# Experts in two lists: tiles that three routed batches fill come first, and the last batch is routed among them

### What does this kernel compute?

```python
q, k, v = jnp.split(x @ w_attn + b_attn, 3, axis=-1)      # 16 heads of 16, rotary on q and k
scores = jnp.where(causal, jnp.einsum('bhtd,bhsd->bhts', q, k), -jnp.inf)
attn = softmax(scores) * E ** (-0.5)
x = layernorm(x + (attn @ v) @ w_proj + b_proj)

probs = softmax(x @ router_w.T)                           # 2048 rows, 8 experts
top_w, top_i = top_k(probs, 2)
top_w = top_w / sum(top_w)
for e in range(8):
    h = silu(x @ ws[e, :512].T) * (x @ ws[e, 512:].T)
    out = out + combine[:, e:e + 1] * (h @ w2s[e].T)
x = layernorm(x + out)
```

### Which lines change?

The expert tiles stand in two lists. The first holds 17 tiles (`NEARLY`), which are full of slots that the first three batches have filled; its table is made in the first drain step, from counts of three batches. The second holds the other 22 and has its own table. Routing, scatter and table of the last batch stand in the loop over tiles: the transposes of its normalised rows in tile 0, logits in tile 1, ranks in tile 3, scatters in tiles 4 to 7, the second table in tiles 5 to 9.

Of the 32 units of the weight split, eight are done in batch 3 with the low part on GpSimd (two instructions in place of one), 14 in the drain steps instead of seven, and ten behind attention instead of 25. The squares are summed in batches 1 and 2 instead of 2 and 3, and the scale is made at the start of batch 3. All hardware loops over batches and tiles are written out. The last projections and transposes take two banks of the accumulator memory (`TB`) instead of six, and the statistics of the last layer norm lie in the buffer of the keys.

```diff
+NEARLY = ((B - 1) * T * TOPK - NX * (P - 1) + P - 1) // P
+NLATE = NTILES - NEARLY
+NPOOL = 8
...
-        SPLIT_AT = {(0, 7): 0, (0, 9): 1, (1, 1): 2, (1, 3): 3, (1, 5): 4, (1, 7): 5, (1, 9): 6}
-
-        ACT_SPLITS = (7, 11), (11, 17), (17, 19), (19, NUNIT)
-        DVE_SPLITS = (7, 15), (15, 16), (16, 17), (17, 19), (19, NUNIT)
+
+
+        END_GATE_AT, END_RANKS_AT, END_COUNT_AT = (0, 5), (0, 6), (0, 9)
+        END_ROUTE_AT = {(0, 2): (0, 1), (0, 3): (2, 3), (0, 4): (4, 5), (0, 6): (6, 7), (0, 7): (8, 9), (0, 8): (10,)}
+
+
+        POOL_SPLIT_AT = {(0, 5): 0, (0, 9): 1, (1, 1): 2, (1, 9): 3, (2, 1): 4, (2, 9): 5, (3, 1): 6, (3, 9): 7}
+        SPLIT_AT = {(0, 1): 8, (0, 3): 9, (0, 5): 10, (0, 7): 11, (0, 8): 12, (0, 9): 13,
+                    (1, 1): 14, (1, 2): 15, (1, 3): 16, (1, 5): 17, (1, 6): 18, (1, 7): 19, (1, 8): 20, (1, 9): 21}
+        ACT_SPLITS = (22, 26), (26, NUNIT)
+        DVE_SPLITS = (22, 28), (28, 30), (30, NUNIT)
...
+            def weights_low(u):
+                pool.wait_ge(s["hi"], u + 1)
+                link(pool.tensor_scalar(WLO[:, :], W1[:, SPARE + u * UNIT:SPARE + (u + 1) * UNIT], SW[:, :], None, ALU.mult))
+                pool.tensor_tensor(w1h[:, (2 * u + 1) * UNIT:(2 * u + 2) * UNIT], WLO[:, :], w1h[:, 2 * u * UNIT:(2 * u + 1) * UNIT],
+                                   ALU.subtract).then_inc(s["lop"], 1)
+                pool.wait_ge(s["lop"], u + 1)
...
-            with pool.Fori(2, B) as b:
-                t.enter(b - 2, 4 * NG + 2 + 1)
+            for b in range(2, B):
                 for k in range(NG):
+                    if (b, k) == (B - 1, 0):
+                        scales()
                     step(b, k)
-                t.leave(B - 2)
-
-            pool.wait_ge(s["f2"], 1)
-            pool.tensor_tensor(ROOT[0][:, :], F2[1][:, :], MHALF[:, :], ALU.pow)
-            pool.tensor_tensor(ROOT[1][:, :], F2[1][:, :], HALF[:, :], ALU.pow).then_inc(s["root"], 1)
-            pool.wait_ge(s["root"], 1)
-            pool.tensor_scalar(SW[:, :], ROOT[0][:, :], WSCALE, None, ALU.mult).then_inc(s["sc"], 1)
-            pool.tensor_scalar(CW[:, :], ROOT[1][:, :], 1.0 / (WSCALE * XSCALE), None, ALU.mult).then_inc(s["sc"], 1)
-            for k in range(2):
-                step(B, k, tails=False)
+                    if b == B - 1:
+                        for u in range(2 * k, 2 * k + 2):
+                            weights_low(u)
+
+            step(B, 0, False, False)
+            for part in range(2):
+                scatter(B - 2, part)
+            residual(B - 1)
+
+            def gather(j):
+
+                q = j % TRIO
+                pool.wait_ge(s_idx[q], nth(j))
+                if j >= TRIO:
+                    pool.wait_ge(f["xt"], j - TRIO + 1)
+                rows = x1_dram[0:(B - 1) * T, :] if j < NEARLY else x1_dram
+                pool.indirect_dma_start(XG[q], None, rows, bass.IndirectOffsetOnAxis(ap=IDXA[:, j, 0:1], axis=0)).then_inc(s_g[q], 16)
+
+            def add_result(j):
+
+                pool.wait_ge(f["ys"], j + 1)
+                if j:
+                    pool.wait_ge(s_acc, j * 16)
+                pool.indirect_dma_start(acc_dram, bass.IndirectOffsetOnAxis(ap=IDXA[:, j, 0:1], axis=0), YS[j % TRIO], None,
+                                        compute_op=ALU.add).then_inc(s_acc, 16)
+
+            pool.wait_ge(s_x1w, 32 * (B - 1))
+            pool.wait_ge(s_zero, 2 * 16)
+            pool.wait_ge(s["pv"], 3 * NU)
+            for j in range(TRIO):
+                gather(j)
             for h in range(2):
                 inverse_std(B - 1, h)
-            for part in range(2):
-                scatter(B - 1, part)
+            for j in range(NTILES):
+                if j + TRIO == NEARLY:
+                    pool.wait_ge(s_x1w, 32 * B)
+                if j + TRIO < NTILES:
+                    gather(j + TRIO)
+                if j:
+                    add_result(j - 1)
+                if j == 4:
+                    pairs(B - 1)
+                if 4 <= j < 8:
+                    scatter_rows(j - 4)
+            add_result(NTILES - 1)
...
-                c = (b - 2) * NX + i
+                c = (b - 1) * NX + i
                 if i == 0:
-                    settle(act, s_w1, (b - 1) * 64)
+                    settle(act, s_w1, b * 64)
...
-                    if u >= 2:
-                        act.wait_ge(s["lo"], u - 1)
+                    if 2 <= u <= NPOOL + 1:
+                        act.wait_ge(s["lop"], u - 1)
+                    elif u >= 2:
+                        act.wait_ge(s["lo"], u - 1 - NPOOL)
...
+                    if b in (1, 2) and n in SQUARES_AT:
                         squares(b, 2 * k + SQUARES_AT[n])
+                    if b == B - 1 and (k, n) in POOL_SPLIT_AT:
+                        weights_high((POOL_SPLIT_AT[k, n], POOL_SPLIT_AT[k, n] + 1))
...
+            columns(0)
+            for j in range(NTILES):
+                if j + 1 < NTILES:
+                    columns(j + 1)
+                silu(j)
+                if j:
+                    result(j - 1)
+                if j == 0:
+                    for h in range(2):
+                        x1_columns(B - 1, h, TB[h])
+                    x1_high(B - 1)
+                elif j == 1:
+                    store_x1(B - 1)
+                elif j == 2:
+                    gate_exp(B - 1)
+            result(NTILES - 1)
...
+            def early_table():
+                dve.wait_ge(s["cnt"], 1)
+                link(dve.tensor_copy(NF[:, :], bank[0][:, 0:NX]))
+                link(dve.tensor_tensor(GE[:, :, 1:16], NF[:, :].unsqueeze(2).broadcast_to([P, NX, 15]),
+                                       thr16[:, 1:16].unsqueeze(1).broadcast_to([P, NX, 15]), ALU.is_ge))
+                link(dve.tensor_reduce(FT[:, :], GE[:, :, 1:16], AX.X, ALU.add))
+                link(dve.tensor_tensor(G8[:, :, :], tri8.rearrange("p (a b) -> p a b", a=NX),
+                                       FT[:, :].unsqueeze(1).broadcast_to([P, NX, NX]), ALU.mult))
+                link(dve.tensor_reduce(CT[:, :], G8[:, :, :], AX.X, ALU.add))
+                places(0, NEARLY)
+                link(dve.tensor_tensor(GP[:, 0:NEARLY, :], GJ[:, 0:NEARLY, :], FT[0:1, :].unsqueeze(1).broadcast_to([1, NEARLY, NX]), ALU.mult))
+                link(dve.tensor_reduce(PJ[:, 0:NEARLY], GP[:, 0:NEARLY, :], AX.X, ALU.add))
+                link(dve.tensor_tensor(PJ[:, 0:NEARLY], jidx[0:1, 0:NEARLY], PJ[:, 0:NEARLY], ALU.subtract))
+                link(dve.tensor_scalar(PJ[:, 0:NEARLY], PJ[:, 0:NEARLY], float(P), None, ALU.mult))
+                entries(0, NEARLY)
+
+                link(dve.tensor_tensor(TAKEN[:, :], FT[:, :], CT[:, :], ALU.subtract))
+                link(dve.tensor_scalar(TAKEN[:, :], TAKEN[:, :], float(NEARLY), 0.0, ALU.add, ALU.max))
+                link(dve.tensor_tensor(TAKEN[:, :], TAKEN[:, :], FT[:, :], ALU.min))
+                dve.tensor_tensor(STEPS[:, 0:NX - 1], TAKEN[:, 1:NX], TAKEN[:, 0:NX - 1], ALU.subtract)
+                link(dve.tensor_scalar(STEPS[:, NX - 1:NX], TAKEN[:, NX - 1:NX], -1.0, None, ALU.mult))
+
+            def places(first, count):
+
+                link(dve.tensor_tensor(GJ[:, 0:count, :], CT[0:1, :].unsqueeze(1).broadcast_to([1, count, NX]),
+                                       jidx[0:1, 0:count].unsqueeze(2).broadcast_to([1, count, NX]), ALU.is_le))
+                link(dve.tensor_reduce(EJ[:, 0:count], GJ[:, 0:count, :], AX.X, ALU.add))
+
+            def entries(first, count):
+
+                link(dve.scalar_tensor_tensor(RJ[:, 0:count], EJ[:, 0:count], float(REGION), PJ[:, 0:count], ALU.mult, ALU.add))
+                link(dve.tensor_copy(TAB[:, 0, first:first + count], RJ[:, 0:count]))
+                dve.tensor_scalar(TAB[:, 1, first:first + count], EJ[:, 0:count], float(NX - 1), None, ALU.min).then_inc(s["tab"], 1)
+
+            def late_table(part):
+
+                if part == 0:
+                    dve.wait_ge(s["cnt"], 2)
+                    link(dve.tensor_copy(NF[:, :], MISC[:, 0:NX]))
+                    link(dve.tensor_tensor(GE[:, :, :], NF[:, :].unsqueeze(2).broadcast_to([P, NX, 16]),
+                                           thr16.unsqueeze(1).broadcast_to([P, NX, 16]), ALU.is_gt))
+                    link(dve.tensor_reduce(NT[:, :], GE[:, :, :], AX.X, ALU.add))
+                elif part == 1:
+                    link(dve.tensor_tensor(LEFT[:, :], NT[:, :], TAKEN[:, :], ALU.subtract))
+                    dve.tensor_tensor(NT[:, :], LEFT[:, :], STEPS[:, :], ALU.subtract)
+                    link(dve.tensor_tensor(G8[:, :, :], tri8.rearrange("p (a b) -> p a b", a=NX),
+                                           LEFT[:, :].unsqueeze(1).broadcast_to([P, NX, NX]), ALU.mult))
+                    link(dve.tensor_reduce(CT[:, :], G8[:, :, :], AX.X, ALU.add))
+                elif part == 2:
+                    places(NEARLY, NLATE)
+                elif part == 3:
```

(154 more changed lines are left out.)

197 lines of the change are left out of this document (64 added, 133 removed).

### What did one profiled run look like?

The page is one execution under the profiler, slowest core; times in us unless marked ns, Lnnn a source line. Parts: engine busy times, 40 slices in busy tenths (PEclk is TensorE's granted clock), DMA queues, the critical chain, the costliest instruction groups (busy, mean ns, idle before and its releaser), DMA issues.

```text
span 567.6 us, 10313 instructions
## 1 busy us (share of the span) xinstructions
PE 447.8 (79%) x2887; PEld 272.5 (48%) x2888; DVE 295.2 (52%) x963; ACT 271.7 (48%) x384; POOL 190.2 (34%) x295
## 2 busy tenths in 40 slices
PE   2998689998986898298864039999999999999900
PEld 1555135455543554155443015666666666666600
DVE  5366988878775787166577902222323232222323
ACT  0567057767685677266963612333333323333214
POOL 0000112122145114512161622554455444554322
PEclk9999579999999899599976559999999999999965
DMA  8366775654686355203002011332333233332254
GB/s 280 99 213 214 227 293 164 199 166 129 180 138 62 103 167 143 41 0 97 18 1 74 1 39 29 58 46 47 55 57 46 47 55 55 55 44 49 29 143 171
DMA packets 49764, 57.24 MB, mean 101 GB/s; under 512 B 12578, under 2 KB 43426, under 8 KB 48179
## 3 DMA queue, kind: packets, MB, share of 16 engines
q1 hardware_dynamic: 34162, 39.64, 24.6%
q0 software_dynamic: 8544, 10.44, 11.4%
q10 hardware_dynamic: 7024, 6.77, 3.9%
HBM read 38.84 MB, written 18.16 MB: 100 GB/s over the span
## 4 chain that ended last, share of the span: by engine, by line
PE 55%; DVE 14%; issue 8%; ACT 8%; DMA 6%; SPq 4%; another core or an unknown queue 3%; ACTq 0%; POOL 0%; DVEq 0%; POOLq 0%
PE PS L1205 19%; PE PS L1226 12%; PE PS L916 5%; PE PS L955 5%; DVE PS L726 4%; SPq L471 3%; PE PS L1219 3%; PE PS L937 3%; DMA qk_parts<-W 2%; PE PS L990 2%; DMA Q<-qk_parts 2%; ACT PT L605 2%; DVE W L828 2%; ACT W L647 2%
## 5 line engine op out<-in xcount | busy, mean ns | idle before, releaser
L726 DVE CUSTOM_DVE_ANT_0 PS<-PS,CB 128x512 f32<-128x512 f32 (+3 forms) x256 | 120.7, 514 | 52.2 <-PE PS L916 34.9
L1205 PE MATMUL PS<-W,PT 128*128 x468 | 116.3, 386 | 3.3 <-issue 2.6
L605 ACT ACTIVATE PT<-PS 128x1024 f32<-128x1024 f32 x80 | 80.6, 1023 | 50.2 <-PE PS L938 40.7
L1130 POOL DMA_INDIRECT sum_rows<-PT,IDXA x39 | 61.7, 1582 | 97.1 <-ACT PT L1160 94.1
L916 PE MATMUL PS<-K,Q 96*128 96x512 bf16 (+3 forms) x256 | 66.9, 327 | 23.5 <-DVE MX L726 12.6
L1178 DVE SCALAR_TENSOR_TENSOR PT<-PS,CW,PT 128x512 f32<-128x512 f32 x39 | 29.3, 751 | 103.9 <-PE PS L1205 101.6
L1226 PE MATMUL PS<-W,PT 128*128 x312 | 73.8, 380 | 0.9 <-DVE PT L1182 0.9
L1205 PEld LDWEIGHTS PS<-W,PT 128*128 128x128 f16 x468 | 44.5, 99 | 43.7 <-issue 8.7
L1226 PEld LDWEIGHTS PS<-W,PT 128*128 128x128 f32 x312 | 59.3, 190 | 12.5 <-issue 1.1
L937 PE MATMUL PS<-Q,K 108*128 108x512 bf16 (+3 forms) x256 | 60.2, 306 | 0.1
L1149 ACT ACTIVATE PT<-PS 128x512 f16<-128x512 f16 x39 | 23.3, 597 | 74.8 <-PE PS L1196 63.0
(11 more groups left out here) (140 smaller groups left out, 599.2 us busy)
## 6 DMA issues: line engine op xcount, KB each, us to landing
W<-w1T SPq DMA_DIRECT2D x8, 1024.0 KB, 5.9
qk_parts<-W SPq DMA_DIRECT2D x16, 384.0 KB, 3.4
K<-qk_parts SPq DMA_DIRECT2D x96, 64.0 KB, 2.4
Q<-qk_parts SPq DMA_DIRECT2D x96, 64.0 KB, 2.4
W<-w2T SPq DMA_DIRECT2D x4, 1024.0 KB
W<-xT SPq DMA_DIRECT2D x4, 512.0 KB, 6.3
x_rows<-X1S ACTq DMA_DIRECT2D x4, 512.0 KB, 3.1
sum_rows<-X ACTq DMA_DIRECT2D x4, 512.0 KB, 4.5
```

What stands on the lines that cost most here:

```text
L605: act.activation(PT[n][:, :], STb[slot_of(k, n)].rearrange("p a n -> p (a n)"), ACT.Exp).then_inc(s["exp"], 1)
L726: last = dve.tensor_tensor_reduce(src, src, maskS[:, TT * P - w:], 1.0, LOW, ALU.add, ALU.max, MX[p][:, h, i:i + 1])
L1130: pool.indirect_dma_start(acc_dram, bass.IndirectOffsetOnAxis(ap=IDXA[:, j, 0:1], axis=0), YS[j % TRIO], None, compute_op=ALU.add).then_in ...
L1205: last = mm(dst, XGT[q][:, x_part, k, :], w1h[:, bass.ds(at, UNIT)], start=(k == x_part == w_part == 0), stop=(k == KC - 1 and x_part == 1))
```

### How long did it take before?

| what | before |
|---|---|
| median of 3 runs | 572.87 us |
| lowest and highest run | 569.2 and 577.38 us |
| the profiled execution, own time | 569.44 us |
| its span in the profile | 567.6 us |
| TensorE busy | 447.8 us (79%) |
| VectorE busy | 295.2 us (52%) |
| ScalarE busy | 271.7 us (48%) |
| GpSimd busy | 190.2 us (34%) |

### What happened to the run time?

Run time went down by 3.1%.

| | before | changed |
|---|---|---|
| median | 573.93 us (10 runs, 569.2 to 577.38) | 555.35 us (10 runs, 553.56 to 561.33) |
| ratio | | 0.9693, 95% interval 0.9651 to 0.9736 |
| profiled execution, own time | 569.44 us | 559.74 us |
| its span | 567.6 us | 557.9 us |

The change makes the kernel 18.6 us faster in the medians. The two profiled executions lie closer together, 9.7 us: that of before is one of its fastest, that of the changed kernel one of its slower ones. The traces are read with that in mind.

What follows compares the result with a forecast made beforehand. The prediction took a serial stretch between attention and expert tiles as the bound: 572.9 - 29 (gap) + 11 (given back) = 555 us, with perhaps a microsecond from unrolled loops; predicted 554 us, range 544 to 563.

Steps and rivals of the forecast that it cites:

- The unrolled loops may return a microsecond: All hardware loops over batches and tiles: writing them out may gain a microsecond, named after the sum of 555 us.
- The gap: Between attention and expert tiles: without last batch's routing and most splits, first expert matmul at about 307 us, 29 us earlier.
- The order forecast for its end: End of the gap: GpSimd issues three gathers before the last normal rows' deviations; VectorE's last two splits follow those rows.
- Given back in attention: Last attention steps: seven more splits cost about 4 us; batch 3: GpSimd's eight splits and the moved squares, 2 us.
- The rival that was written down: GpSimd's splits delay batch 3's row maxima, last batch's scatters delay expert-loop gathers: 13 us more, 567 us; no separate chance.
- Given back in the tiles: Expert loop, bound by TensorE: last batch's transposes and logits cost 3 us at full clock, waits around them 2 us.

### Why was the prediction right in its number and wrong in its reasons?

The prediction was 554 us in a range of 544 to 563, and the kernel took 555.35. **The main cause of the gain is not the one that it named: with the hardware loops written out and nothing else changed, the kernel before takes 553.3 us (573.4 beside it), as much as the whole change gains.** Lists and split together add nothing measurable to that (555.4 against 553.3): what the lists give, the new split and the work put into the tiles take back. The forecast had 18 us net from lists and split and 1 from the loops; measured it was nothing and 20. Two large errors cancelled, so the number was luck.

- *"The unrolled loops may return a microsecond."* This step failed. They returned 20.1 us in the medians. The attention loops alone gave 13.5 us (558.3 against 571.8). TensorE's loop over tiles gave 4.6 us in the profiles (203.9 to 199.3 us from first to last expert matmul); written out alone it gave 2.6 us in the medians, which is not clear of noise. In attention one place stands out, from the row maxima of unit 13 to those of unit 14 (of 16 units of four heads, counted from 0), 25.9 us before and 14.1 with the loops written out: in the kernel before, TensorE, VectorE and ScalarE all stand still for 9.9 us there. It was in the page before, as the dip of the three in slice 17 (TensorE 2, VectorE 1, ScalarE 2 tenths, GpSimd at 5), and outside the stretch that the prediction looked at.
- *The gap: first expert matmul 29 us earlier, the last attention work unmoved.* From the last exponential to the first expert matmul the time fell from 53.2 to 20.0 us, 33 us, so this term was about right for the stretch, and its mechanism too: in the kernel before, TensorE waited 23.5 us there for rows gathered behind the routing of the last batch. The order forecast for its end was seen: gathers, deviations, normal rows, last two splits, first matmul. Starting from written-out loops, the lists alone shorten the stretch from 52.7 to 31.3 us, the split alone only to 49.1, both to 20.0: moving splits out saves 3.6 us while the routing stands there, and 11.3 once it is out. The lists' part is read from a fast execution (538.3 us, the median being 549.3) and may be smaller in others.
- *Given back in attention: 4 us for more splits in the last steps, 2 us for GpSimd's.* This failed by the most. Attention's last exponential comes 30.4 us later than with the loops alone (304.8 against 274.4), where 6 were forecast. In the changed kernel ScalarE waited 16.0 us for GpSimd's low parts, 9.3 us of it at once. Each costs GpSimd 1.56 and 1.15 us, where VectorE takes 0.75 us, and they stand in its queue behind the scatters and a residual of 2.35 us. Without GpSimd's splits the stretch from unit 13 to 14 took 13.3 us instead of 24.2, the last exponential came 19.8 us earlier (285.0), and the kernel took 548.4 us; the interval of its ratio (0.9454 to 0.9758) overlaps that of the changed kernel, so the stages show it more firmly than the medians. The last steps, from the last maxima to the last exponential, took 29.1 us with 14 units in them, against 17.9 in the kernel before and 20.2 with the loops alone, both with seven: 9 to 11 us, not 4. The split without the lists took 23.4 us there, about what was forecast; the rest comes with lists and split together. The rival that was written down, splits that hold up attention, was the real loss.
- *Given back in the tiles: 5 us.* It was 7.0 us (206.3 against 199.3, loops written out in both). Of the two parts of this term, transposes and logits took 2.9 us (1.04 and 1.85) for 3 forecast; the rest comes to 4 rather than 2. Against the kernel before, only 2.4 us show, since the loop that went hid the rest.

Sum by the profiles, against the kernel before: loops 8.9 us in attention, 0.5 behind it and 4.6 in the tiles, together 14.0 gained; then 32.7 gained behind attention, 30.4 lost in it, 7.0 lost in the tiles, together 4.7 lost. That makes 9.3 of the 9.7 us between the two spans. The profiled execution of before was one of its fastest, so the medians show more: 20.1 us for the loops and 18.6 for the whole.

That lists and split are worth nothing holds for the two taken together and with the loops written out. With the new split in place the lists gain 16 us (571.3 to 555.4); with the old one, 4 us that are not clear of noise (553.3 to 549.3). No run has the two lists with the attention loops kept, so how the lists do beside the standstill was not tested.

The Trainium skill, page "GPSIMD Engine Reference", section 4.1 Engine selection, puts GpSimd at about half the speed of VectorE for elementwise work with two inputs. The trace agrees in direction: 1.15 us for GpSimd's subtraction against 0.75 us for the VectorE instruction that scales and subtracts at once. That GpSimd needs a second instruction (1.56 us) costs more.

The Trainium skill, page "Runtime: NRT & Kernel Launch", section "Instruction fetch mechanics", says that a taken branch to code outside the fetched window forces a fetch before execution goes on, and prefers written-out code. By that rule the time would be lost at the branches. The trace doesn't show that for the large part: the loops over batches branch back between 174 and 203 us (SyncE first, GpSimd last), the standstill starts at 227 us inside a pass, and no packet of an instruction queue moved between 227 and 238 us. Whether the 4.6 us of the loop over tiles (11 passes) are of that kind wasn't tried.

What stays open is what sets off the standstill. It came where SyncE issues the loads of K and Q of the next unit while GpSimd issues scatters. It was there with SyncE and GpSimd written out and the other three not (571.4 us), nearly gone with SyncE alone written out (562.9 us), gone with all five (558.3 us), and with three it was in the profiled execution of 571.5 us while the other four took at most 560.0. No set of loops explains that. Nor does it suffice that the two streams overlap: with all loops written out GpSimd's four scatters fell in the time of SyncE's issues as well, and its six issues for Q took 2.77 us instead of 10.20. Their exact timing may decide; that is a guess, and no run here isolates it.

### What carries over to other kernels?

When a change comes with a rewriting that is meant as mere form (loops written out, buffers renamed), time that rewriting alone: here it gave as much as the whole change, and the change hid a loss (GpSimd's splits). Look in the profile's page for slices in which TensorE, VectorE and ScalarE dip at once, also outside the stretch of the change, and treat them as a cost of their own. Work moved to an idle engine is free only if nobody waits for it in order: two instructions of 1.56 and 1.15 us on GpSimd, behind its scatters and a residual, stopped ScalarE for 9.3 us. And price a move by the stage it leaves and the stage it enters together: taking splits out of the gap saved 3.6 us while the routing still filled it, and 11.3 once the routing was out.

### What did the runs show of the hardware that was not expected?

- Standstills of 3 to 10 us in which ScalarE, VectorE and TensorE all wait, while GpSimd goes on with scatters and a residual; after the one of 9.9 us in the kernel before they resume within 0.8 us of each other. In it SyncE's register moves take 0.70 us in place of 0.03; in that of the kernel with SyncE and GpSimd written out, six issues of transfers take 10.20 us in place of 2.77.
- They seem to come and go between executions: the kernel with three engines written out took 571.5 us with two of them, and 557.6 to 560.0 us in its other executions, which were not profiled.
- TensorE's loop over tiles costs 4.6 us in the profiles (203.9 against 199.3) in 11 passes, 0.4 us a pass, in a stretch in which TensorE is otherwise nearly full.
- The standstill also lowers TensorE's granted clock: it stood from 227.7 to 238.3 us and had half clock from 229.4 to 243.1, so the mean was 0.74 over the 25.9 us with the standstill, and 1.00 over the 14.1 us without.
